# Moving a mixture-of-experts kernel's routing ahead of its shared network, with the expert weight splits on one engine

## The chip, the cores and the metric

The kernel runs on one core of a Trainium2 chip, as one program. The metric is the device time of an execution in microseconds (us), the median of several executions. Engines are named PE (TensorE), DVE (VectorE), ACT (ScalarE), POOL (GpSimd) and SP (SyncE, which here only issues DMAs). "PEld" is PE's weight load.

## What is computed

1024 tokens of 256 features go through a linear layer with a low-rank adapter and then through a mixture-of-experts block: 16 experts of inner width 176, four for each token, and a shared gated network of inner width 704.

```python
h = cond(x)                                            # x @ W.T plus a low-rank adapter chosen per batch entry
logits = h @ router_w.T                                # (1024, 16)
probs = softmax(logits)
top_vals, top_idx = top_k(probs, 4)
top_vals = top_vals / max(top_vals.sum(-1), 1e-09)
comb = zeros((N, E)).at[arange(N)[:, None], top_idx].add(top_vals)
g = einsum('nh,ehi->eni', h, w_gate); u = einsum('nh,ehi->eni', h, w_up)
y = einsum('eni,eih->enh', silu(g) * u, w_down)
routed = einsum('enh,ne->nh', y, comb)
shared = silu(h @ sh_gate) * (h @ sh_up) @ sh_down
out = x + routed + sigmoid(h @ sh_gate_w) * shared
```

## The kernel before

Everything is float32, done on PE as three products of a rounded "hi" part and a remainder "lo" part (hi hi, hi lo, lo hi). So each weight and each activation is first split: ACT copies the hi part, then DVE or POOL subtracts to get the lo part. The order on every engine is written out by hand, and semaphores join the engines.

**Stages.** First the adapted linear layer (`h_ps`, ACT copies `hT`, L638). Then the shared network in six chunks `f` of 128 inner columns (the last of 64), each in two halves `t` of 512 tokens. For a unit (f, t), PE's `gate_up` makes gate and up (12 matmuls, 6 for the last chunk, L1276), ACT takes the Silu (`gate_half`, L662), DVE multiplies (`multiply`, L896), ACT takes the hi part (`high_half`, L670), DVE the lo part (`low_part`, L904), and PE's `down` adds it into `acc` (6 matmuls, L1297). PE's loop over f interleaves gate_up of one unit with down of an earlier one (L1346 to L1366). ACT's loop is `chunk` (L734), DVE's is at L1044.

**Routing** is woven into that loop. PE makes the logits (`gates`, L1246), ACT copies them, PE transposes them to token rows (`transpose_logits`, L1256), DVE does the softmax behind the first units (`softmax`, L883), picks four experts (`choose`, L911; `weigh`, L920), and PE counts tokens per expert (`count`, L1312, at f = 2). From the counts DVE works out a slot for every (token, expert) pair (`place_experts`, L939; `place_pairs`, L948), builds one-hot tables of lane and tile (`one_hot`, L959, with half of the tile tables on POOL, `tile_hots`, L510), and PE turns them into the token number of every slot (`tabulate`, L1328, at f = 4). `take_tokens` (L970) then releases the gathers on POOL (`gather`, L550). `place_segments` (L977) and `mask_slots` (L996) make the tables that the routed part indexes with; they stand at f = 5.

**Expert weights.** ACT makes the hi parts of the 16 experts' gate and up weights between its units (`split_high`, L677, placed by `ACT_WITHIN` and `ACT_BEHIND`). The lo parts are shared between POOL (11 experts, L519) and DVE (5 experts, L1004, placed by `DVE_WITHIN` and `DVE_BEHIND`). POOL also makes the lo parts of the shared weights (`chunk_gate_up`, L496; `chunk_down`, L503), in an order written out at L527 to L548.

**Routed part.** 47 segments v, each one tile of 128 sorted slots with one expert: POOL gathers the rows, PE transposes them, `gate_up_seg` (L1402), `transpose_inner` (L1424), `down_seg` (L1433), and DVE sums into `y`. Segment 0 waits for the tables and for all 16 lo parts (L1409 to L1411). `transpose_shared` (L1368) brings the shared result to token rows before segment 1. POOL sends finished tiles to memory (`send`, L560). At the end the four rows of each token are read back and added to x.

Of the kernel before, what the change touches and what calls it, by code (L numbers as in the profile page):

```python
# [32 lines left out]
ALU = mybir.AluOpType  # L33
# [8 lines left out]
def adaln_moe_ffn(nc, x, adapter_idx, cond_w, cond_a, cond_b, scalings, router_w, w_gate, w_up,  # L42
# [34 lines left out]
    POOL_LOWS, DVE_LOWS = 11, 5  # L77
# [18 lines left out]
    with ExitStack() as ctx:  # L96
# [14 lines left out]
        with ExitStack() as hots:  # L111
            lane_hot = sb("lane_hot", [P, NT, TOP_K, P], BF16, at=hots)
# [37 lines left out]
        with ExitStack() as passing:  # L150
            sb("first_experts", [P, LATE, KD, 2 * I], at=passing)
            h_row = sb("h_row", [P, NT, D], at=passing)
            shifted = sb("shifted", [P, NT, E], at=passing)
            expd = sb("expd", [P, NT, E], at=passing)
            probs = sb("probs", [P, NT, E], at=passing)
            picked = sb("picked", [P, NT, E], at=passing)
        routed_gu_hi = sb("routed_gu_hi", [P, E, KD, 2 * I], F32R)
# [22 lines left out]
        token = sb("token", [P, NT, TOP_K])  # L180
# [5 lines left out]
        low_sign = sb("low_sign", [P, 1])  # L186
        top_w = sb("top_w", [P, NT, TOP_K])
# [10 lines left out]
        with ExitStack() as early:  # L198
            tile_hot = sb("tile_hot", [P, NT, TOP_K, TILES], FP16, at=early)
            mx = sb("mx", [P, NT], at=early)  # L200
            den = sb("den", [P, NT], at=early)
            rden = sb("rden", [P, NT], at=early)
            top = sb("top", [P, NT, 8], at=early)
# [3 lines left out]
            topsum = sb("topsum", [P, NT], at=early)  # L207
            rtop = sb("rtop", [P, NT], at=early)
# [4 lines left out]
            lane_f = sb("lane_f", [P, NT, TOP_K], at=early)  # L213
            tile_f = sb("tile_f", [P, NT, TOP_K], at=early)
            sb("behind_rows", [P, 24], at=early)
# [1288 lines left out]
```

## Time and profile before

| what | value |
|---|---|
| median of 3 runs | 249.62 us (245.6 to 252.22) |
| the profiled execution | 245.51 us, its span 243.6 us |
| mean granted TensorE clock | 0.901 |
| busy share of the span | PE 80%, PEld 66%, DVE 71%, ACT 47%, POOL 52% |

The profiled execution is 245.51 us long, of which the span of instructions is 243.6 us and 1.9 us lies around it. Times in the trace count from the start of the span. The shared network runs from about 21 to 98 us, the routed part from there to 218 us, and reading back and adding takes the rest. Busy shares are means over stages with different limits, so the stages are read one by one.

### The profile page before, as it was taken

The numbers are of one execution on the slowest core, as the hardware profiler recorded it, in microseconds if no ns is written. First come the engines' busy times: TensorE is split into PE (matmuls) and PEld (weight loads), VectorE is DVE, ScalarE is ACT, GpSimd is POOL, SyncE is SP. The second block draws the span as 40 slices with busy tenths as digits, with TensorE's granted clock in tenths as the row PEclk, the third lists the DMA queues.
The fourth block names the chain that finished last, engine by engine and source line by source line (L and its number), as shares of the span: only waits on it lengthen the run. The fifth ranks groups of instructions, "written<-read, shape, count | busy, mean of one in ns | idle before, by whom it ended". The sixth has DMA issues, their size and how long they took to land.

```text
span 243.6 us, 4128 instructions
## 1 busy us (share of the span) xinstructions
PE 195.4 (80%) x1069; PEld 160.7 (66%) x1069; DVE 173.7 (71%) x462; ACT 114.4 (47%) x282; POOL 126.1 (52%) x145
## 2 busy tenths in 40 slices
PE   6899999799977836999999997797799999980000
PEld 6787777478754515898989886686588888860000
DVE  0583496888999794889999963554567777750893
ACT  2547998195742315277777653443453444410000
POOL 5003466688992980188888544757444444441000
PEclk9999999999997955599999999979999999995555
DMA  6999999980004210691212114234331111114972
GB/s 158 285 338 337 317 256 229 207 263 3 1 0 143 75 63 25 203 306 52 66 46 66 46 45 143 93 112 150 117 101 65 68 45 66 67 65 137 375 307 87
DMA packets 26142, 33.66 MB, mean 138 GB/s; under 512 B 4536, under 2 KB 21768, under 8 KB 25864
## 3 DMA queue, kind: packets, MB, share of 16 engines
q1 hardware_dynamic: 21568, 24.66, 34.2%
q0 software_dynamic: 3072, 8.39, 10.7%
q10 hardware_dynamic: 1480, 0.34, 0.7%
q8 instruction: 10, 0.16, 0.3%
q14 instruction: 12, 0.10, 0.1%
HBM read 22.91 MB, written 6.29 MB: 120 GB/s over the span
## 4 chain that ended last, share of the span: by engine, by line
POOL 24%; issue 24%; DVE 20%; PE 14%; DMA 7%; ACT 7%; ACTq 1%; POOLq 0%; SPq 0%; DVEq 0%
POOL picks L565 12%; POOL rows L556 9%; PE acc L1175 6%; POOL down_lo L572 4%; DVE x_sb L1156 4%; DVE inner_lo L907 3%; DMA pick_sb<-picks 3%; DVE lane_hot L963 3%; DMA router_sb<-in_L_ffn_router_w_dram 3%; DVE silu L901 2%; DVE routed_gu_lo L1009 2%; PE up_ps L1175 2%; ACT routed_gu_hi L684 2%; ACT inner_hi L674 2%; DVE tile_hot L966 2%
## 5 line engine op out<-in xcount | busy, mean ns | idle before, releaser
L565 POOL DMA_INDIRECT picks<-y,slot_dest x32 | 32.0, 1000 | 38.1 <-DVE y L1123 34.3
L556 POOL DMA_INDIRECT rows<-h_rows,slot_token x32 | 32.5, 1014 | 25.2 <-PE up_ps L1389 11.2
L1032 DVE TENSOR_TENSOR hg_lo<-hs,hg_hi 128x256 fp32r<-128x256 f32 x47 | 25.9, 550 | 11.7 <-issue 7.3
L1419 PE MATMUL gate_ps<-routed_gu_hi,hg_hi 128*128 x94 | 28.0, 381 | 5.3 <-ACT hg_hi L730 5.0
L1123 DVE SCALAR_TENSOR_TENSOR y<-acc,weights,y 128x256 f32 x47 | 22.5, 479 | 8.1 <-PE acc L1457 3.6
L786 ACT ACTIVATE r_silu<-gate_ps 128x176 f32<-128x176 f32 x47 | 14.9, 317 | 28.4 <-PE gate_ps L1419 18.3
L524 POOL TENSOR_TENSOR routed_gu_lo<-routed_gu,routed_gu_hi 128x704 fp32r<-128x704 f32 x11 | 19.2, 1753 | 11.7 <-ACT routed_gu_hi L684 11.7
L709 ACT ACTIVATE hs<-up_ps 128x256 f32<-128x256 f32 x32 | 12.3, 384 | 25.5 <-PE up_ps L1389 20.6
L1419 PE MATMUL gate_ps<-routed_gu_hi,hg_lo 128*128 x94 | 23.3, 330 | 0.0
L1419 PE MATMUL gate_ps<-routed_gu_lo,hg_hi 128*128 x94 | 23.1, 328 | 0.0
L730 ACT ACTIVATE hg_hi<-hs 128x256 fp32r x47 | 19.4, 412 | 2.5 <-PE gate_ps L1419 0.6
L1094 DVE TENSOR_TENSOR innerT_lo<-acc,innerT_hi 128x256 fp32r<-128x256 f32 x47 | 19.4, 413 | 1.5 <-ACT innerT_hi L793 1.2
L1419 PEld LDWEIGHTS gate_ps<-routed_gu_hi,hg_hi 128*128 128x128 f32 x94 | 14.8, 198 | 8.3 <-issue 6.2
L1084 DVE TENSOR_TENSOR r_inner<-gate_ps,r_silu 128x112 f32<-128x112 f32 x47 | 12.7, 270 | 10.3 <-ACT r_silu L786 8.9
L793 ACT ACTIVATE innerT_hi<-acc 128x256 fp32r<-128x256 f32 x47 | 18.1, 385 | 3.4 <-PE acc L1430 3.3
L1389 PE MATMUL up_ps<-ident,rows 128*128 128x128 f32 x64 | 14.8, 316 | 5.5 <-DMA rows<-h_rows,slot_token 5.3
L674 ACT ACTIVATE inner_hi<-silu 128x512 fp32r<-128x512 f32 (+1 forms) x12 | 7.6, 631 | 24.9 <-DVE silu L901 24.9
L1156 DVE SCALAR_TENSOR_TENSOR x_sb<-pick_sb,top_w,x_sb 128x256 f32<-128x256 f32 x32 | 13.3, 480 | 7.1 <-DMA pick_sb<-picks 6.9
L1457 PE MATMUL acc<-down_hi,innerT_hi 112*128 x47 | 17.3, 368 | 1.2 <-ACT innerT_hi L793 1.2
L1457 PE MATMUL acc<-down_pair,innerT_lo 64*128 x47 | 18.1, 385 | 0.0
L500 POOL TENSOR_TENSOR shared_gu_lo<-shared_gu,gu_hi 128x256 fp32r<-128x256 f32 x10 | 9.4, 960 | 15.8 <-ACT gu_hi L618 15.8
L1419 PEld LDWEIGHTS gate_ps<-routed_gu_lo,hg_hi 128*128 128x128 f32 x94 | 16.9, 195 | 0.0
(202 smaller groups left out, 513.9 us busy)
## 6 DMA issues: line engine op xcount, KB each, us to landing
pick_sb<-picks SPq DMA_DIRECT2D x8, 512.0 KB, 7.7
routed_gu<-in_L_ffn_w_gate_dram SPq DMA_DIRECT2D x8, 352.0 KB, 5.2
routed_gu<-in_L_ffn_w_up_dram SPq DMA_DIRECT2D x8, 352.0 KB, 7.1
down_short<-in_L_ffn_w_down_dram SPq DMA_DIRECT2D x2, 1024.0 KB, 18.2
y<-zeros SPq DMA_DIRECT2D x2, 1024.0 KB
down_w<-in_L_ffn_w_down_dram SPq DMA_DIRECT2D x1, 1792.0 KB, 14.7
y<-zeros SPq DMA_DIRECT2D x12, 128.0 KB
x_sb<-in_x_dram SPq DMA_DIRECT2D x2, 512.0 KB, 6.2
```

The lines of the kernel that those rows point to most:

```text
L524: nc.gpsimd.tensor_tensor(lo, raw, f32(hi), ALU.subtract).then_inc(routed_lo_pool, 1)
L556: nc.gpsimd.indirect_dma_start(rows[:, t % ROWS, :], None, h_rows, bass.IndirectOffsetOnAxis(ap=slot_token[:, t:t + 1], axis=0)).then_inc( ...
L565: nc.gpsimd.indirect_dma_start(picks, bass.IndirectOffsetOnAxis(ap=slot_dest[:, t:t + 1], axis=0), y[:, t % RING, :], None).then_inc(sent[ ...
L730: nc.scalar.activation(hg_hi[:, v % 2, :, :].rearrange("p k s -> p (k s)"), hs[:, bass.ds(ring[v], 1), :, :].rearrange("p o k s -> p (o k ...
L793: nc.scalar.activation(innerT_hi[:, v % 2, :, :].rearrange("p q s -> p (q s)"), innerT_ps[v % 2][:, 0:2 * P], ACT.Copy).then_inc(innerT_hi ...
L1032: nc.vector.tensor_tensor(hg_lo[:, v % 2, :, :].rearrange("p k s -> p (k s)"), hs[:, bass.ds(ring[v], 1), :, :].rearrange("p o k s -> p (o ...
L1094: nc.vector.tensor_tensor(innerT_lo[:, v % 2, :, :].rearrange("p q s -> p (q s)"), innerT_ps[v % 2][:, 0:2 * P], f32(innerT_hi[:, v % 2, : ...
L1123: nc.vector.scalar_tensor_tensor(out=at, in0=y_ps[v % 2][:, 0:D], scalar=weights[:].rearrange("p t e -> p (t e)")[:, bass.ds(weight[v], 1) ...
L1156: ins = nc.vector.scalar_tensor_tensor(out=x_sb[:, n, :], in0=pick_sb[:, k, n, :], scalar=top_w[:, n, k:k + 1], in1=x_sb[:, n, :], op0=ALU ...
L1175: mm = nc.tensor.matmul(dst, w, m, start=first and j == 0, stop=last and j == len(terms) - 1)
L1419: mm = nc.tensor.matmul(rgu_ps[b][:, 0:2 * I], h[:, b, k, :], w[:, bass.ds(expert[v], 1), k, :].rearrange("p o c -> p (o c)"), start=n == ...
L1457: mm = nc.tensor.matmul(y_ps[b][:, 0:D], t, w, start=j == 0, stop=j == len(terms) - 1)
```

## The change

The routing moves ahead of the shared network. DVE takes the top four straight from the logits and works the softmax of the four out much later (at f = 4). The counts come at f = 0 and the token table at f = 2. Each quarter of the one-hot tables is three wide DVE instructions with broadcast operands, and POOL makes none. All 16 lo parts are POOL's; 12 of them stand before the first gathers, four behind. The first four tiles are gathered at once, segment v waits for lo parts v + 1 only, and `transpose_shared` stands behind segment 1's gate and up.

```diff
-    ACT_WITHIN = {(0, 0): (0, 1), (0, 1): (2, 3), (1, 0): (5,), (1, 1): (6,), (2, 0): (7,), (2, 1): (11,),
-                  (3, 0): (12,), (3, 1): (14,)}
-    ACT_BEHIND = {(0, 1): (4,), (2, 0): (8, 9, 10), (3, 0): (13,), (3, 1): (15,)}
-    DVE_WITHIN = {(0, 1): (2,), (4, 1): (12,), (5, 0): (14,)}
-    DVE_BEHIND = {(0, 0): (0,), (4, 0): (11,)}
+    ACT_WITHIN = {(0, 0): (0,), (0, 1): (2,), (1, 0): (4,), (1, 1): (6,), (2, 0): (8,), (2, 1): (10,),
+                  (4, 0): (12,), (4, 1): (14,)}
+    ACT_BEHIND = {(0, 0): (1,), (0, 1): (3,), (1, 0): (5,), (1, 1): (7,), (2, 0): (9,), (2, 1): (11,),
+                  (4, 0): (13,), (4, 1): (15,)}
...
+            for f, es in enumerate(((0, 1), (2, 3, 4), (5, 6, 7), (8, 9, 10, 11))):
+                chunk_gate_up(f)
+                chunk_down(f)
+                split_low(es)
             chunk_gate_up(4)
-            tile_hots((2, 4))
             chunk_down(4)
...
-            for t in range(2):
+            for t in range(ROWS):
                 gather(t)
-            split_low((13, 15))
+            chunk_gate_up(5)
+            chunk_down(5)
+            split_low(range(LATE, E))
             down_low(0)
...
+            copy_logits(0)
+            copy_logits(1)
+            high_parts(*shared_parts(1))
+            copy_row(0)
+            copy_row(1)
+            copy_row(2)
             for f in range(SHARED):
-                chunk(f, shared_parts(f + 1) if f + 1 < SHARED else None, P if f < SF else SR)
+                chunk(f, shared_parts(f + 1) if 0 < f < SF else None, P if f < SF else SR)
...
             def choose():
+                dve.wait_ge(tok_ready, 1)
+                tok = tok_ps[:, 0:NT * LG].rearrange("p (n e) -> p n e", e=LG)[:, :, 0:E]
                 for n in range(NT):
-                    last = nc.vector.max(top[:, n, :], probs[:, n, :])
+                    last = nc.vector.max(top[:, n, :], tok[:, n, :])
...
+            def one_hot(j):
                 dve.wait_ge(pool_step, 13)
-                for k in range(TOP_K):
-                    last = nc.vector.tensor_scalar(lane_hot[:, n, k, :], lanes[:], lane_f[:, n, k:k + 1], None,
-                                                   ALU.is_equal)
...
+                w = NT * TOP_K // 4
+                at = slice(j * w, (j + 1) * w)
+                nc.vector.tensor_tensor(lane_hot[:, at, :], lanes[:].unsqueeze(1).to_broadcast([P, w, P]),
+                                        lane_f[:, at].unsqueeze(2).to_broadcast([P, w, P]), ALU.is_equal)
+                step(nc.vector.tensor_tensor(tile_hot[:, at, :], tiles[:].unsqueeze(1).to_broadcast([P, w, TILES]),
+                                             tile_f[:, at].unsqueeze(2).to_broadcast([P, w, TILES]), ALU.is_equal))
+                nc.vector.tensor_tensor(tile_hot[:, at, :], tile_hot[:, at, :],
+                                        token[:, at].unsqueeze(2).to_broadcast([P, w, TILES]),
+                                        ALU.mult).then_inc(hot_done, 1)
...
-            between = {(0, 1): [softmax], (2, 0): [take_counts], (4, 1): [take_tokens], (SF, 1): [mask_slots]}
-            behind = {(0, 1): [choose], (1, 0): [weigh], (2, 0): [place_experts], (2, 1): [place_pairs],
-                      (5, 0): [place_segments]}
-            lanes_between = {(3, 0): (0,), (3, 1): (3,), (4, 0): (6, 7)}
-            lanes_behind = {(3, 0): (1, 2), (3, 1): (4, 5)}
+            choose()
+            weigh()
+            between = {(0, 1): [take_counts, place_experts], (2, 1): [take_tokens], (3, 0): [place_segments],
+                       (3, 1): [mask_slots], (4, 0): [softmax]}
+            behind = {(0, 1): [place_pairs], (2, 1): [shift]}
+            hots_between = {(1, 1): 1, (2, 0): 3}
+            hots_behind = {(1, 0): 0, (1, 1): 2}
...
             gates(0)
+            gates(1)
+            pe.wait_ge(hT_done, NH * KD)
+            transpose_h(0)
+            transpose_logits()
+            transpose_h(1)
+            transpose_h(2)
             gate_up(0, 0, slot_of(0))
-            gates(1)
+            transpose_h(3)
             gate_up(0, 1, slot_of(0))
-            transpose_logits()
-            pe.wait_ge(hT_done, NH * KD)
-            transpose_h()
+            pe.wait_ge(logit_copied, 1)
+            count()
             for f in range(1, SHARED):
...
-                if f == SF:
+                if f == 3:
                     pe.wait_ge(token_done, 1)
                 gate_up(f, 0, slot_of(f), short)
...
                 gate_up(f, 1, slot_of(f), short)
-                if f == SF - 1:
+                if f == 2:
                     pe.wait_ge(inner_done, unit_of(f, 0) + 1)
                     tabulate()
...
-                if v == 0:
-                    pe.wait_ge(routed_lo_pool, POOL_LOWS)
-                    pe.wait_ge(routed_lo_dve, DVE_LOWS)
+                if v < E:
+                    pe.wait_ge(routed_lo_done, v + 1)
```

ACT gains `keep_logits`, a copy of the logits out of PSUM that waits for the picks, and its hi parts from expert 12 on wait for the late softmax. DVE gains `shift` (two subtractions of the largest logit, behind unit (2, 1)).

## Rows read from the trace of the kernel before

**Rows 1.** Stretches: busy us (instructions) of PE, PEld, DVE, ACT, POOL; clock; DMA.

```profile
71.00:76.00 5.00, 1.72 (x35) 1.43 (x33) 5.00 (x14) 1.61 (x5) 2.60 (x4) 1.00 0.00 0
76.00:80.00 4.00, 4.00 (x11) 2.73 (x11) 2.77 (x6) 1.58 (x2) 1.58 (x1) 0.57 0.82 264
84.00:93.30 9.30, 1.97 (x5) 0.79 (x4) 8.28 (x21) 2.12 (x4) 6.29 (x6) 0.62 0.18 56
93.30:104.20 10.90, 10.89 (x42) 9.47 (x43) 6.87 (x16) 3.56 (x10) 1.62 (x2) 0.54 0.42 130
104.20:137.00 32.80, 32.80 (x214) 28.84 (x212) 31.97 (x84) 24.61 (x73) 27.64 (x30) 1.00 0.32 98
```

**Rows 2.** Timeline of PE: start, us, line, matmuls, out<-in, shapes, count.

```profile
30.55 1.53 PE L1272 MATMUL acc<-ident,hT 128*128 128x128 f32 x12
...
54.48 0.63 PE L1175 MATMUL gate_ps<-hT_hi,gu_hi 128*128 128x512 f32 x2
...
57.27 0.39 PE L1175 MATMUL acc<-inner_hi,dn_hi 128*128 128x512 f32 x1
...
58.65 0.63 PE L1175 MATMUL gate_ps<-hT_hi,gu_hi 128*128 128x512 f32 x2
...
104.22 0.57 PE L1419 MATMUL gate_ps<-routed_gu_hi,hg_hi 128*128 x2
```

**Rows 3.** Waits between 20 and 103 us: who waited for whom, total, times, longest.

```profile
PE gate_ps L1419 <- ACT hg_hi L730: 5.0, 1, 5.0
```

**Rows 4.** Timeline of ACT: copies of h, an expert's hi part, an inner hi part.

```profile
22.84 1.20 ACT L638 ACTIVATE hT<-acc 128x512 f32<-128x512 f32 x2 [0.27 <-DVE hT_lo L877]
...
39.30 0.78 ACT L684 ACTIVATE routed_gu_hi<-routed_gu 128x704 fp32r<-128x704 f32 x1
...
47.99 0.63 ACT L674 ACTIVATE inner_hi<-silu 128x512 fp32r<-128x512 f32 x1 [5.01 <-DVE silu L901]
```

**Rows 5.** Timeline of DVE: lo parts and a short cast.

```profile
40.93 1.50 DVE L907 TENSOR_TENSOR inner_lo<-silu,inner_hi 128x512 fp32r<-128x512 f32 x1 [0.70 <-ACT inner_hi L674]
...
48.65 0.69 DVE L907 TENSOR_TENSOR inner_lo<-silu,inner_hi 128x512 fp32r<-128x512 f32 x1 [0.70 <-ACT inner_hi L674]
...
57.89 0.84 DVE L953 CAST slot_i<-slot_k 128x32 int32<-128x32 f32 x1
...
81.36 3.95 DVE L1009 TENSOR_TENSOR routed_gu_lo<-routed_gu,routed_gu_hi 128x704 fp32r<-128x704 f32 x1
```

**Rows 6.** Timeline of POOL over the same stretches: lo parts of experts (L524) and of shared weights (L500).

```profile
40.16 1.72 POOL L524 TENSOR_TENSOR routed_gu_lo<-routed_gu,routed_gu_hi 128x704 fp32r<-128x704 f32 x1 [2.02 <-ACT routed_gu_hi L684]
41.83 1.87 POOL L500 TENSOR_TENSOR shared_gu_lo<-shared_gu,gu_hi 128x256 fp32r<-128x256 f32 x2
...
56.54 2.15 POOL L524 TENSOR_TENSOR routed_gu_lo<-routed_gu,routed_gu_hi 128x704 fp32r<-128x704 f32 x1
...
81.15 3.37 POOL L524 TENSOR_TENSOR routed_gu_lo<-routed_gu,routed_gu_hi 128x704 fp32r<-128x704 f32 x2
```

**Rows 7.** Timeline of DVE: first and last pick, last step of weigh, segments' first and last.

```profile
36.45 0.70 DVE L914 MAX8 top<-probs 128x8 f32<-128x16 f32 x8
...
38.27 0.17 DVE L917 FIND_INDEX8 top_i<-top,probs 128x8 uint32<-128x16 f32 x1
...
42.35 0.72 DVE L922 CAST top_f<-top_i 128x64 f32<-128x64 uint32 x1
...
45.38 1.21 DVE L927 CAST picked_b<-picked 128x128 bf16<-128x128 f32 x1
...
86.36 0.15 DVE L979 CAST begin_i<-begin 1x16 int32<-1x16 f32 x1
...
89.65 0.19 DVE L993 SCALAR_TENSOR_TENSOR weight_of<-tile_of,segs 1x47 int32<-1x47 f32 x1
```

**Rows 8.** Groups of DVE instructions by shape: busy us, mean ns of one, idle before.

```profile
L963 DVE TENSOR_SCALAR lane_hot<-lanes,lane_f 128x128 bf16<-128x128 bf16 x32 | 10.0, 349 | 0.0
...
L999 DVE TENSOR_TENSOR reached<-slots,begin 128x544 bf16<-128x544 f32 x1 | 0.7, 725 | 0.1
```

More of the change, by code:

```diff
@@ L179, in adaln_moe_ffn @@
         tiles = sb("tiles", [P, TILES], FP16)
-        token = sb("token", [P, NT, TOP_K])
+        token = sb("token", [P, NT * TOP_K], FP16)
         slots = sb("slots", [P, TILES])
@@ L508, in chunk_down @@
                 last.then_inc(wdn_lo_done, 1)
-            def tile_hots(tiles_of):
-                for n in tiles_of:
-                    pool.wait_ge(tile_f_done, 1)
-                    for k in range(TOP_K):
-                        last = nc.gpsimd.tensor_scalar(tile_hot[:, n, k, :], tiles[:], tile_f[:, n, k:k + 1],
-                                                       token[:, n, k:k + 1], ALU.is_equal, ALU.mult)
-                    last.then_inc(tile_hot_done, 1)
             def split_low(experts_of):
@@ L1328, in tabulate @@
             def tabulate():
-                for n in range(NT):
-                    pe.wait_ge(hot_done, n + 1)
-                    if n % 2 == 0:
-                        pe.wait_ge(tile_hot_done, n // 2 + 1)
-                    for k in range(TOP_K):
-                        mm = nc.tensor.matmul(token_ps[:, 0:TILES], lane_hot[:, n, k, :], tile_hot[:, n, k, :],
-                                              start=n == 0 and k == 0, stop=n == NT - 1 and k == TOP_K - 1)
+                pairs = NT * TOP_K
+                for i in range(pairs):
+                    pe.wait_ge(hot_done, i * 4 // pairs + 1)
+                    mm = nc.tensor.matmul(token_ps[:, 0:TILES], lane_hot[:, i, :], tile_hot[:, i, :],
+                                          start=i == 0, stop=i == pairs - 1)
                 mm.then_inc(token_ready, 1)
             gates(0)
+            gates(1)
[4 more added lines that the diff above has]
+            transpose_h(2)
             gate_up(0, 0, slot_of(0))
-            gates(1)
+            transpose_h(3)
             gate_up(0, 1, slot_of(0))
-            transpose_logits()
-            pe.wait_ge(hT_done, NH * KD)
-            transpose_h()
+            pe.wait_ge(logit_copied, 1)
+            count()
             for f in range(1, SHARED):
                 short = f == SF
-                rows_f = SR if short else P
-                if f == SF:
+                if f == 3:
                     pe.wait_ge(token_done, 1)
                 gate_up(f, 0, slot_of(f), short)
-                if f == 2:
-                    pe.wait_ge(inner_done, unit_of(f, 0))
-                    count()
                 if f == 1:
                     pe.wait_ge(hrow_copied, NT // 2)
+                    pe.wait_ge(count_copied, 1)
                     down(0, 0, slot_of(0), first=True)
                 down(f - 1, 1, slot_of(f - 1), first=f == 1)
+                gate_up(f, 1, slot_of(f), short)
                 if f == 2:
-                    pe.wait_ge(count_copied, 1)
-                gate_up(f, 1, slot_of(f), short)
-                if f == SF - 1:
                     pe.wait_ge(inner_done, unit_of(f, 0) + 1)
@@ L1471, in _ @@
                 gate_up_seg(v)
+                if v == 1:
+                    transpose_shared()
                 transpose_inner(v - 1)
```

188 lines of the change are left out of this document (76 added, 112 removed).

## The prediction

> **What bounds the kernel now.** I read the busy shares first, then the stretches, then the waits, and the timelines of PE, DVE, POOL and ACT last. No engine is full over the whole span, so the limit changes from stage to stage. In the routed part PE never rests: 32.80 us busy of 32.80 [rows 1]. The change leaves that loop alone, so only the start of it can move. Segment 2's first matmul stands at 104.22 us [rows 2]; I call it the mark. What follows the mark takes 245.5 - 104.2 = 141.3 us and I carry it over unchanged.
>
> Ahead of the mark PE rests and runs slowly. Between 84 and 93.3 us it is busy for 1.97 us of 9.3 [rows 1]; the wait that ends last there is segment 0's for its hi part, 5.0 us [rows 3], and that part waits for the routing tables. From 93.3 to 104.2 us PE is busy throughout at a clock of 0.54, the lower of its two levels [rows 1]. Earlier, from 71 to 76 us, it waits for the one-hot tables, and the next 4 us run at 0.57 [rows 1].
>
> How much is that in all? A gate_up takes 57.27 - 54.48 = 2.79 us, a down 58.65 - 57.27 = 1.38 us, a transpose 1.53 / 12 = 0.13 us [rows 2]. The shared network is ten units of 4.17 us, and two short ones whose gate_up is half as long, 2 x 2.77: 47.2 us. The changed order issues from gates(1) to the mark also: gates(1), half a gate_up, 1.4; 24 transposes 3.1; 48 small matmuls for counts and tokens, at 1.72 / 35 = 0.05 [rows 1], 2.4; segments 0 and 1 without their down, 20 matmuls at 32.80 / 214 = 0.153 [rows 1], 3.1; six row transposes and 16 of the shared result 2.8. Sum 60.0 us. The same work stands in the kernel before, and its mark at 104.2 less 60.0 and less the start near 22.9 (where the second half's copies of h begin [rows 4]) leaves 21.3 us of rest and slow clock. That is all that the change can win.
>
> **The shared port.** One thing in the trace decides what it does win. The same DVE subtraction of 512 columns takes 0.69 us when POOL is idle and 1.50 us at 40.93 us [rows 5]. POOL's lo part of an expert then runs from 40.16 to 41.88 us [rows 6]: 41.88 and most of 0.69 make DVE's end at 42.43. So DVE waited until POOL's instruction was over. The short cast at 57.89 us takes 0.84 us [rows 5] where short steps take 0.17 [rows 7], and it ends with POOL's lo part at 56.54 + 2.15 = 58.69 us [rows 6]. POOL's wait is in that 2.15, against 1.72. The two take turns, one instruction each.
>
> **The change part by part.** DVE loses five experts' lo parts and POOL gains them, at 1.72 us each [rows 6], 8.6 us, for the tile tables it gives away. On DVE, a quarter of the lane tables is 8 x 128 = 1024 columns with two SBUF inputs. No row has that shape. From 0.69 us at 512 columns [rows 5] to 0.725 us at 544 [rows 8] a column costs about 1.1 ns, so I take 1.25 us, and 0.42 us for each of the two 256-column steps: 2.1 us a quarter, 8.4 us in all. The lane tables alone were 10.0 us before, waits included [rows 8]; so the tables cost DVE less, though each has to get the port three times a quarter. The lower bound is half the rate, 0.7 us for 1024 columns. By the Trainium skill (VectorE: DVE Perf Modes, section on the perf-mode tier table) a two-input operation on bf16 reaches at most twice the plain rate, where a one-input one reaches four times; that would favour the old form, and with its doubled rate the sum below would be some 2 us less. No run yet shows this form.
>
> Routing starts from the logits at 23.5 us (the first copy of h of the second half is done then [rows 4]): gates 1.4, a copy 0.6, transposes 1.0, so tokens' logits are there at 26.5. Picking takes 2.0 us (36.45 to 38.44 [rows 7]); weigh took 4.2 us (42.35 to 46.59 [rows 7]) beside POOL, and POOL is idle now, so 2.5: picks at 31.0. The late softmax costs the start nothing.
>
> Now the stalls of PE, each as the step that is late:
> 1. gate_up(1,0) waits for POOL's second shared lo part, behind experts 0 and 1. Expert 1's hi part comes after the first unit's multiply 0.69, hi part 0.63, a copy 0.6 and itself 0.78 [rows 4], at 33.6; its lo 1.72 and two shared ones at about 0.75 [rows 6], with two turns of DVE, end at 37.5. PE is through its queue at 34.6 (23.5 + 1.4 + 3.1 + 5.6 + 1.0). Stall 2.9 (least 2.4).
> 2. place_pairs is seven DVE steps in a row, some 2.4 us alone. POOL holds experts 2 to 4 ready by then, so three steps wait up to 1.7 us each. It starts behind the counts, place_experts and low_part(0,1), which end with POOL's shared parts at 38.2, and ends at 38.2 + 2.4 + 3 x 1.7 = 45.6. PE, at work again from 37.5, has by 45.9 done two gate_ups and two downs (8.4 us). Then it waits for multiply(1,0) and its hi part until 46.9, does that down by 48.3, and waits for chunk 2's hi part on ACT and its two lo parts on POOL until 50.2: 1.0 + 1.9 = 2.9 (least 0).
> 3. The tables' quarters 0 and 1 stand before low_part(1,1), for which down(1,1) waits. From 47.6 DVE has to do 4.2 us of tables, a multiply and a low_part of 0.7 each, and waits for a shared part twice (0.7) and for experts 5, 6 and 7 in turn (up to 1.7 each, 4.8 in all as the multiply covers some): 59.5. PE has done gate_up(2,0) and half the down by 54.0. Stall 5.5 (least 1.2: the 4.2 and 1.4 with no waits).
> 4. Quarter 3 ends 0.6 us behind gate_up(2,1); then the tokens' second short step waits for expert 8: 0.6 + 1.4 = 2.0 (least 1.0).
> 5. low_part(2,1) and shift's two steps take turns with experts 9 to 11, so multiply(3,0) comes 0.6 us late; then place_segments, 3.5 us (86.36 to 89.84 [rows 7]), stands ahead of low_part(3,0): 4.2 (least 1.5).
> 6. mask_slots, the late softmax, and at f = 5 ACT's queue (four hi parts of 0.78, the down weights) ahead of segment 0's hi part: an estimate of 3.0 (least 2.0).
> 7. A rest as long as stall 3 drops the clock, as after 71 to 76 us [rows 1]: 4 us at 0.57 lose 1.7, so 2.0 (least 0).
>
> Sum 22.5 us. The mark stands at 23.5 + 60.0 + 22.5 = 106.0 us, 1.8 later than before, so 245.5 + 1.8 = 247.3 us. With the least of each, 8.1 us, the mark is 91.6 and the time 232.9.
>
> Costed at nothing: four gathers at once, hidden behind f = 4 (POOL's queue reaches them at about 81 us); experts 12 to 15 behind them, 6.9 us, which with chunk 5 hold back the fifth gather to about 101 us, some 2 us before PE wants its rows. If that cover goes, each us late is one lost. The earlier x reload and h_row store on SP wait for nothing new.
>
> **The rivals.** Against the forecast (stalls move from behind the routing to in front of it, and eat the 21 us):
> A. *The port costs little.* If DVE mostly finds POOL idle, because ACT's hi parts come late, stalls 2 to 5 and 7 fall towards their least: 232.9 to 240, centre 236. For it: the rows show POOL waiting for ACT too (2.02 us [rows 6]). Against: every two-input or short DVE step beside a POOL lo part in these rows waited.
> B. *Slower: POOL keeps the port through a run of lo parts.* At 81.36 us one DVE subtraction took 3.95 us, through two POOL instructions back to back, 3.37 us [rows 5, 6]. In the new order experts 2 to 4, 5 to 7 and 8 to 11 stand in runs. Five such double waits, in place_pairs and the tables, add 5 x 1.7 = 8.5 us: 256. From three on (5 us) it decides. Against: the other rows show turns.
> C. *The gain is hidden anyway*: the port is cheap, but the fifth gather is late, and the mark waits for POOL at about 100: 241. I count it with A's upper end.
>
> **How the numbers follow.** The recorded execution, 245.5, is at the low end of the runs (median 249.62, 245.6 to 252.22), so my sum is low by up to 4 us against a median and I do not add that. Forecast 0.43, with its own range 241 to 252; A and C 0.34; B 0.23. The time is 247. The range leaves out A's lower half and B's upper half, each about 0.1: 235 to 255. A difference of 2%, 5 us, is about what a measurement of this kernel can tell from none. Faster by over 2%: A, C and a little of the forecast, 0.36; within 2%: 0.42; slower: most of B, 0.22.
>
> **What would show it.** Tokens' picks near 31 us and the token table near 66; POOL's first gather near 81 instead of 78; PE rests before gate_up(1,0), down(1,1) and down(3,0); short DVE steps of 1 to 1.9 us beside POOL's 1.7; lane-table quarters of 1.25 us where alone; the mark at 106, and 141 us behind it. I am wrong if place_pairs takes under 3.5 us, if down(1,1) follows gate_up(2,0) without a rest, or if the time behind the mark changes.

## The result, and the profile after it

The kernel after takes 257.25 us in the median (254.62 to 259.29, 10 runs), the kernel before 246.79 us (245.39 to 252.22, 10 runs) beside it on the same chip: a ratio of 1.0401, 95% interval 1.0345 to 1.0457. It is slower by 4%, and outside the range on record. The profiled execution took 256.16 us, with a span of 254.3 us and a mean granted clock of 0.896. Some executions of every kernel come out one or two per cent longer: the medians here and below take them in, the ratios leave them out.

First the stretches of after that answer to [rows 1]: the end of the shared network, a stretch around the longest rest, the two first segments, and the routed part from segment 2 on. Columns: busy us (instructions) of PE, PEld, DVE, ACT and POOL, then the granted clock, the DMA share and GB/s.

```profile
76.80:86.70 9.90, 9.52 (x42) 7.35 (x41) 5.51 (x14) 7.34 (x13) 3.32 (x5) 1.00 0.18 53
86.70:94.70 8.00, 1.76 (x8) 0.88 (x6) 7.45 (x2) 2.60 (x4) 7.96 (x6) 0.85 0.00 0
94.70:111.30 16.60, 15.64 (x59) 12.12 (x60) 7.07 (x15) 7.24 (x16) 5.05 (x6) 0.66 0.27 84
111.30:153.00 41.70, 40.16 (x257) 34.88 (x255) 40.26 (x108) 28.76 (x84) 28.14 (x30) 1.00 0.28 88
```

From 86.7 to 94.7 us PE is busy for 1.76 us of 8.0; before, its emptiest stretch stood at 84 to 93.3 [rows 1]. DVE and POOL are full in that stretch, with two and six instructions. The stretch behind it runs at a clock of 0.66. PE's longer waits between 36 and 110 us say what it stood for (its timeline, with the wait in brackets):

```profile
36.80 0.73 PE L1154 MATMUL gate_ps<-hT_hi,gu_hi 128*128 128x512 f32 x2 [2.81 <-POOL shared_gu_lo L497]
...
48.83 0.73 PE L1154 MATMUL gate_ps<-hT_hi,gu_hi 128*128 128x512 f32 x2 [0.51 <-POOL shared_gu_lo L497]
...
56.88 1.22 PE L1154 MATMUL acc<-inner_lo,dn_hi 128*128 128x512 f32 x2 [4.09 <-DVE inner_lo L897]
...
65.36 0.73 PE L1154 MATMUL gate_ps<-hT_hi,gu_hi 128*128 128x512 f32 x2 [0.53 <-DVE slot_token L963]
...
76.21 0.74 PE L1154 MATMUL acc<-inner_lo,dn_hi 128*128 128x512 f32 x2 [2.71 <-DVE inner_lo L897]
...
94.67 1.22 PE L1154 MATMUL acc<-inner_lo,dn_hi 128*128 128x512 f32 x2 [6.24 <-DVE inner_lo L897]
111.34 0.57 PE L1396 MATMUL gate_ps<-routed_gu_hi,hg_hi 128*128 x2
...
113.77 0.59 PE L1396 MATMUL gate_ps<-routed_gu_hi,hg_lo 128*128 x2 [1.54 <-DVE hg_lo L1014]
```

The first five are the waits that the prediction numbered 1 to 5, each shorter than written there or as long. The sixth, 6.24 us at the low part of down(4,1), has no number in it. It waits for one DVE instruction:

```profile
84.15 0.69 DVE L897 TENSOR_TENSOR inner_lo<-silu,inner_hi 128x512 fp32r<-128x512 f32 x1 [1.46 <-ACT inner_hi L652]
...
87.22 7.39 DVE L897 TENSOR_TENSOR inner_lo<-silu,inner_hi 128x512 fp32r<-128x512 f32 x1 [0.75 <-ACT inner_hi L652]
```

```profile
62.87 0.74 POOL L504 TENSOR_TENSOR shared_d_lo<-shared_d,dn_hi 128x256 fp32r<-128x256 f32 x1 [0.54 <-ACT dn_hi L738]
63.56 7.29 POOL L512 TENSOR_TENSOR routed_gu_lo<-routed_gu,routed_gu_hi 128x704 fp32r<-128x704 f32 x4
...
86.75 0.74 POOL L504 TENSOR_TENSOR shared_d_lo<-shared_d,dn_hi 64x256 fp32r<-64x256 f32 x1 [1.15 <-ACT dn_hi L738]
87.45 6.57 POOL L512 TENSOR_TENSOR routed_gu_lo<-routed_gu,routed_gu_hi 128x704 fp32r<-128x704 f32 x4
93.97 1.23 POOL L544 TENSOR_TENSOR down_lo<-down_w,down_hi 112x256 fp32r<-112x256 f32 x1
```

The lo part of one half took 0.69 us at 84.15, that of the next, of the same shape, 7.39 us at 87.22, as POOL goes through a 64x256 subtraction and the lo parts of experts 12 to 15. The four took 6.57 us, 1.64 each: POOL did not let DVE in once. I call such a wait of DVE, through several instructions of POOL, a stand. Compare POOL's earlier run of four, experts 8 to 11 at 63.56: 7.29 us, 1.82 each, with these DVE instructions beside it:

```profile
63.61 1.69 DVE L963 TENSOR_SCALAR slot_token<-slot_dest 128x32 uint32<-128x32 uint32 x1
65.22 0.68 DVE L897 TENSOR_TENSOR inner_lo<-silu,inner_hi 128x512 fp32r<-128x512 f32 x1
65.82 1.78 DVE L866 TENSOR_TENSOR shifted<-logit,top 128x128 f32<-128x128 f32 x1
67.53 1.70 DVE L868 TENSOR_TENSOR shifted<-top 128x32 f32<-128x32 f32 x1
```

There the token step and the two of shift (which take 0.18, 0.28 and 0.18 us where nothing disturbs them) waited for one part of an expert each, and each got in behind it. So in the one run DVE had its turns and in the other it had none. Why?

### The profile page after: what moved, and what is told of

Its sections match the earlier page's. It is cut to its first block, busy times and chain, and to the rows that moved or that the text cites. A ratio compares the mean times of both kernels' runs of the same rounds, so it can differ in the third digit from the quotient of the medians.

```text
span 254.3 us, 4087 instructions
## 1 busy us (share of the span) xinstructions
PE 199.2 (78%) x1069; PEld 163.0 (64%) x1069; DVE 177.8 (70%) x421; ACT 116.2 (46%) x283; POOL 125.4 (49%) x134
## 4 chain that ended last, share of the span: by engine, by line
PE 29%; DVE 23%; issue 21%; POOL 14%; DMA 6%; ACT 4%; ACTq 0%; SPq 0%; POOLq 0%; DVEq 0%
POOL picks L537 10%; PE gate_ps L1396 7%; PE acc L1154 6%; PE acc L1434 6%; DVE inner_lo L897 4%; DVE x_sb L1135 3%; PE up_ps L1367 3%; DMA router_sb<-in_L_ffn_router_w_dram 3%; POOL rows L528 3%; DMA pick_sb<-picks 3%; DVE silu L891 2%; DVE lane_hot L951 2%; PE up_ps L1154 2%; PE gate_ps L1154 2%; DVE tile_hot L953 1%
## 5 line engine op out<-in xcount | busy, mean ns | idle before, releaser
L528 POOL DMA_INDIRECT rows<-h_rows,slot_token x32 | 30.9, 967 | 23.8 <-PE up_ps L1367 14.6
L512 POOL TENSOR_TENSOR routed_gu_lo<-routed_gu,routed_gu_hi 128x704 fp32r<-128x704 f32 x16 | 29.1, 1839 | 12.3 <-ACT routed_gu_hi L663 12.3
L1014 DVE TENSOR_TENSOR hg_lo<-hs,hg_hi 128x256 fp32r<-128x256 f32 x47 | 26.7, 567 | 10.0 <-issue 5.4
L1396 PE MATMUL gate_ps<-routed_gu_hi,hg_hi 128*128 x94 | 28.1, 381 | 1.1 <-ACT hg_hi L709 1.0
L897 DVE TENSOR_TENSOR inner_lo<-silu,inner_hi 128x512 fp32r<-128x512 f32 (+1 forms) x12 | 16.9, 1409 | 5.1 <-ACT inner_hi L652 5.0
L1154 PE MATMUL acc<-inner_lo,dn_hi 128*128 128x512 f32 (+1 forms) x24 | 9.2, 470 | 13.0 <-DVE inner_lo L897 13.0
L1396 PEld LDWEIGHTS gate_ps<-routed_gu_hi,hg_lo 128*128 128x128 f32 x94 | 17.2, 197 | 1.8 <-DVE hg_lo L1014 1.8
```

The source lines that it names most:

```text
L512: nc.gpsimd.tensor_tensor(lo, raw, f32(hi), ALU.subtract).then_inc(routed_lo_done, 1)
L528: nc.gpsimd.indirect_dma_start(rows[:, t % ROWS, :], None, h_rows, bass.IndirectOffsetOnAxis(ap=slot_token[:, t:t + 1], axis=0)).then_inc( ...
L897: nc.vector.tensor_tensor(inner_lo[0:rows, t, :], inner[0:rows, t, :], f32(inner_hi[0:rows, t, :]), ALU.subtract).then_inc(inner_lo_done, 1)
L1014: nc.vector.tensor_tensor(hg_lo[:, v % 2, :, :].rearrange("p k s -> p (k s)"), hs[:, bass.ds(ring[v], 1), :, :].rearrange("p o k s -> p (o ...
L1154: mm = nc.tensor.matmul(dst, w, m, start=first and j == 0, stop=last and j == len(terms) - 1)
L1396: mm = nc.tensor.matmul(rgu_ps[b][:, 0:2 * I], h[:, b, k, :], w[:, bass.ds(expert[v], 1), k, :].rearrange("p o c -> p (o c)"), start=n == ...
```

## What set POOL's two runs apart

**One wait.** POOL waits for the end of its 64x256 subtraction ahead of the run.

```diff
+            pool.wait_ge(wdn_lo_done, SHARED)
             split_low(range(LATE, E))
```

> The changed kernel with one wait more on POOL: ahead of the lo parts of experts 12 to 15 it waits for the end of its own 64x256 subtraction. It then takes at most 2.5 us (0.69 and one expert part of 1.64), down(4,1) rests at most 1.5 us instead of 6.24, and the kernel comes to 249 to 252 us. Rival 'no pause': POOL lets VectorE in only where it pauses itself, the wait stands ahead of the run and changes nothing inside it: 7.4 us again, and 256 to 258 us. Rival 'not the cause': the long subtraction becomes short and the time stays at 256 to 258, since the chain has something else to wait for.

```profile
90.78 0.81 DVE L898 TENSOR_TENSOR inner_lo<-silu,inner_hi 128x512 fp32r<-128x512 f32 x1 [0.74 <-ACT inner_hi L653]
...
94.35 1.01 DVE L898 TENSOR_TENSOR inner_lo<-silu,inner_hi 64x512 fp32r<-64x512 f32 x1 [0.70 <-ACT inner_hi L653]
...
96.67 0.79 DVE L898 TENSOR_TENSOR inner_lo<-silu,inner_hi 64x512 fp32r<-64x512 f32 x1 [0.70 <-ACT inner_hi L653]
```

```profile
90.31 0.73 POOL L504 TENSOR_TENSOR shared_d_lo<-shared_d,dn_hi 64x256 fp32r<-64x256 f32 x1 [1.16 <-ACT dn_hi L739]
91.12 7.88 POOL L512 TENSOR_TENSOR routed_gu_lo<-routed_gu,routed_gu_hi 128x704 fp32r<-128x704 f32 x4
```

248.63 us; ratio to the kernel before 1.0008 (0.9967 to 1.0049) against 1.0401: the whole loss is gone with one wait. The lo part at 90.78 got in at the wait itself, as it ends at 91.59 and POOL's run begins at 91.12; it does not tell the theories apart. The lo parts at 94.35 and 96.67 do: 1.01 and 0.79 us, and the run takes 7.88 us in place of 6.57. So the turns are back inside a run that has no wait of its own, as in the run at 63.56 of after, and "no pause" falls. "Not the cause" falls by the time. The execution profiled here is the longest of ten (252.48 us); with the same wait, the one of the kernel with the four small subtractions below (249.3 us) has 0.81, 1.00 and 0.80 us for these three.

**A wait ahead of each part.** The same ahead of each of the four.

```diff
-            split_low(range(LATE, E))
+            pool.wait_ge(wdn_lo_done, SHARED)
+            for e in range(LATE, E):
+                split_low((e,))
+                pool.wait_ge(routed_lo_done, e + 1)
```

> The changed kernel with a wait on POOL for the end of its own previous instruction ahead of each of the lo parts of experts 12 to 15 (four waits). 'Out of step' and 'no pause' both expect turns here: VectorE's subtraction of half (4,1) takes at most 2.5 us, the kernel 249 to 252 us. It tells them apart only together with the run with one wait. 'Not the cause': 256 to 258 us although the subtraction is short.

247.9 us, ratio 1.0007 (0.9972 to 1.0041): as with one wait. More than one adds nothing.

**Two of the four back on DVE.** POOL makes 13 and 15, DVE 12 and 14.

```diff
-            split_low(range(LATE, E))
+            split_low((13, 15))
...
-                       (3, 1): [mask_slots], (4, 0): [softmax]}
+                       (3, 1): [mask_slots], (4, 0): [softmax], (4, 1): [lambda: low_on_dve(12)], (5, 0): [lambda: low_on_dve(14)]}
...
```

> One part of the change undone: of the last four experts POOL makes the lo parts of 13 and 15 only, VectorE those of 12 (between its product and its lo part of half (4,1)) and 14 (the same in half (5,0)), as before. If turns are lost in POOL's run of any length, VectorE stands through two parts (3.4 us) and then does its own 1.0 us: 12's instruction of about 4.4 us and the lo part behind it come 1 to 2 us earlier than in the changed kernel: 255 to 257 us. If two parts are short enough, or turns are taken, 251 to 254.

```profile
87.08 0.88 DVE L1025 TENSOR_TENSOR routed_gu_lo<-routed_gu,routed_gu_hi 128x704 fp32r<-128x704 f32 x1
87.91 4.46 DVE L898 TENSOR_TENSOR inner_lo<-silu,inner_hi 128x512 fp32r<-128x512 f32 x1
```

```profile
87.44 1.12 POOL L505 TENSOR_TENSOR shared_d_lo<-shared_d,dn_hi 64x256 fp32r<-64x256 f32 x1 [1.16 <-ACT dn_hi L739]
88.52 3.30 POOL L513 TENSOR_TENSOR routed_gu_lo<-routed_gu,routed_gu_hi 128x704 fp32r<-128x704 f32 x2
91.79 1.17 POOL L545 TENSOR_TENSOR down_lo<-down_w,down_hi 112x256 fp32r<-112x256 f32 x1
```

The lo part again stands through POOL's whole run, 4.46 us: the rest of the 64x256 instruction and two parts. It ends at 92.37 us, so that its own 0.69 us begin about where the run ends (91.82), and down_lo behind it waits for it (1.17 us, where it takes 0.74 undisturbed). A short run behind the 64x256 instruction gives no turn either. The four runs took 251.53 us (the profiled one), 255.68, 256.99 and 258.24 beside 247.6 of the kernel before; by how much it is slower, and why three of the four are as slow as after, is left open.

**The cause put in elsewhere.** Four subtractions over 64 partitions, 64x12 each into a scratch tile, ahead of the run 8 to 11 of the kernel with one wait.

```diff
...
                 chunk_down(f)
+                if f == 3:
+                    for j in range(4):
+                        nc.gpsimd.tensor_tensor(half[0:SR, j * 12:j * 12 + 12], ident[0:SR, 0:12], ident[0:SR, 0:12], ALU.subtract)
                 split_low(es)
```

> The kernel with one wait (248.6 us), and the suspected cause put in at a second place: behind POOL's lo part of chunk 3 stand four tiny subtractions over 64 of the 128 partitions (64x12 each, into a scratch tile), directly ahead of its run of experts 8 to 11, which in the changed kernel gave VectorE a turn after every part (63.56 to 70.85). 'Out of step' expects that VectorE's next instruction on that port, the 1.69 us of take_tokens or the first one of shift, stands until the whole run is over, 5.5 to 7.5 us; gate_up(3,0) waits for take_tokens if it is that one (3 to 5 us on the kernel: 251 to 255 us), else place_segments and down(3,0) come later by 2 to 4 us (250 to 253). The rival (what runs ahead of the run doesn't matter): turns as before, no VectorE instruction above 2.2 us there, 247 to 249.5 us.

```profile
63.16 0.70 POOL L521 TENSOR_TENSOR half<-ident 64x12 f32<-64x12 f32 x4
63.82 6.63 POOL L513 TENSOR_TENSOR routed_gu_lo<-routed_gu,routed_gu_hi 128x704 fp32r<-128x704 f32 x4
```

```profile
63.22 0.18 DVE L968 TENSOR_SCALAR slot_token<-slot_dest 128x32 uint32<-128x32 uint32 x1
63.78 7.22 DVE L902 TENSOR_TENSOR inner_lo<-silu,inner_hi 128x512 fp32r<-128x512 f32 x1 [0.39 <-ACT inner_hi L657]
70.93 0.28 DVE L871 TENSOR_TENSOR shifted<-logit,top 128x128 f32<-128x128 f32 x1
71.13 0.18 DVE L873 TENSOR_TENSOR shifted<-top 128x32 f32<-128x32 f32 x1
```

The run that gave turns now gives none: DVE's lo part of half (2,1) stands for 7.22 us through all four, and POOL needs 6.63 us for them in place of 7.29. 0.70 us of work over half the partitions in front of a run are enough to take the turns away. That four small instructions over all partitions would not do it was not run; but in after the single instructions ahead of the two runs took 0.74 us each and differ in their partitions, 128 at 62.87 (turns) and 64 at 86.75 (none). My price for it was wrong: ratio 1.0014 (0.9965 to 1.0063), no loss against the kernel with one wait. The token step had slipped in just ahead (0.18 us at 63.22), and what DVE does behind the run then goes undisturbed, 0.28 and 0.18 us for shift in place of 1.78 and 1.70. In turns DVE had got no more than three steps and a lo part through the same 7 us. PE's wait moved: 3.54 us at the low part of down(2,1) in place of 2.73 at that of down(3,0). A stand costs what PE waits longer, and DVE's queue behind it can make that up.

**Gathers do it too.** In the kernel before, the row that I read as a double wait (3.95 us through two parts, [rows 5, 6]) stood behind two gathers. A memset over all partitions and a wait for it go between.

```diff
...
+            nc.gpsimd.memset(pause[:], 0.0).then_inc(paused, 1)
+            pool.wait_ge(paused, 1)
             split_low((13, 15))
```

> The kernel before, with one small memset over all partitions on POOL and a wait for its end between its two gathers and the lo parts of experts 13 and 15, where VectorE's lo part of expert 12 stood through both (3.95 us). 'Out of step', with gathers as a second thing that does it: the 3.95 fall to 2.6 us or less (0.88 and at most one part of 1.64). If gathers leave POOL in step: 3.9 again. On the kernel 0 to 1.5 us less either way, within its spread: 246 to 248 us.

```profile
80.98 0.12 POOL L579 MEMSET pause<- 128x1 f32 x1
81.18 4.41 POOL L526 TENSOR_TENSOR routed_gu_lo<-routed_gu,routed_gu_hi 128x704 fp32r<-128x704 f32 x2
```

```profile
81.07 0.88 DVE L1013 TENSOR_TENSOR routed_gu_lo<-routed_gu,routed_gu_hi 128x704 fp32r<-128x704 f32 x1
81.87 2.18 DVE L911 TENSOR_TENSOR inner_lo<-silu,inner_hi 64x512 fp32r<-64x512 f32 x1
83.98 1.65 DVE L983 CAST begin_i<-begin 1x16 int32<-1x16 f32 x1
```

The two parts take 4.41 us in place of 3.37 [rows 6]. DVE's lo part of expert 12, which took 3.95 us, gets in at the wait and takes 0.88; the next two steps have a turn each, 2.18 us behind the first part and 1.65 behind the second. 247.94 us, ratio 0.9924 (0.987 to 0.9978). So the kernel before had the same stand, and its row was there to be read. Which of the two, the memset or the wait, gives the turns back was not tried apart.

## What else the sum had wrong, and what can be won

**The four parts in the segment loop** at segments 3, 5, 7 and 9 instead of behind chunk 5.

```diff
-            split_low(range(LATE, E))
...
+                if v in (3, 5, 7, 9):
+                    split_low((LATE + (v - 3) // 2,))
```

> The changed kernel with the lo parts of experts 12 to 15 taken out of POOL's order behind chunk 5 and put into the segment loop, one each at segments 3, 5, 7 and 9 (they are needed from segment 12 on). Theory that the run stands in VectorE's way: no expert part is on POOL while VectorE makes the lo part of half (4,1), it takes 0.69 to 1.1 us, down(4,1) follows without a rest (6.24 us before), the half clock behind that rest goes with it (some 2 us), and the first segment starts 7 to 8 us earlier, near 94; the kernel 248 to 250 us, or 1 to 3 us more if the four parts stand in the way of VectorE's instructions of segments 3 to 9 (0.41 us each, four of a segment). Rival 'not the cause': the first segment stays within 2 us of 101.9 and the kernel within 255 to 258.

255.57 us, ratio 1.03 (1.023 to 1.037). The stand is gone and segment 0 starts at 96.62 us, 5.3 earlier; but segments 3 to 15 take 35.8 us instead of 28.2. PE's waits there, totals, times and longest:

```profile
PE gate_ps L1397 <- DVE hg_lo L1015: 6.0, 5, 1.5
```

In the loop DVE is busy for 27.65 us of 28.1 without the parts (the kernel with a wait for each, 109.5 to 137.6 us). What one more part of POOL takes from it, PE waits for in this loop.

This trace also bounds the rule of what takes the turns away:

```profile
89.22 0.73 POOL L504 TENSOR_TENSOR shared_d_lo<-shared_d,dn_hi 64x256 fp32r<-64x256 f32 x1 [1.16 <-ACT dn_hi L739]
89.92 1.24 POOL L544 TENSOR_TENSOR down_lo<-down_w,down_hi 112x256 fp32r<-112x256 f32 x1
...
118.73 1.70 POOL L512 TENSOR_TENSOR routed_gu_lo<-routed_gu,routed_gu_hi 128x704 fp32r<-128x704 f32 x1
```

```profile
89.70 0.86 DVE L898 TENSOR_TENSOR inner_lo<-silu,inner_hi 128x512 fp32r<-128x512 f32 x1 [0.75 <-ACT inner_hi L653]
...
115.84 0.92 DVE L1015 TENSOR_TENSOR hg_lo<-hs,hg_hi 128x256 fp32r<-128x256 f32 x1
...
118.19 2.55 DVE L1015 TENSOR_TENSOR hg_lo<-hs,hg_hi 128x256 fp32r<-128x256 f32 x1
```

Behind the same 64x256 instruction, with only a down_lo to follow, DVE got in at once (0.86 us). Behind a gather it got in ahead of a down_lo (0.92 us), but not ahead of an expert's part: hg_lo, 0.41 us undisturbed, takes 2.55 to 2.68 us beside each of the four. So a gather or half the partitions take the turns away only where a long instruction follows. That agrees with the theory, in which the part of POOL that is ahead has done a short one before the rest is through, and it means that a wait ahead of each of these parts might have helped, which was not tried. I had expected 248 to 253 us.

**Stall 1 alone**: POOL's chunk 1 ahead of experts 0 and 1, in the kernel with one wait.

```diff
-            for f, es in enumerate(((0, 1), (2, 3, 4), (5, 6, 7), (8, 9, 10, 11))):
+            for f, es in enumerate(((), (0, 1, 2, 3, 4), (5, 6, 7), (8, 9, 10, 11))):
```

> The kernel with one wait, with POOL's chunk 1 ahead of the lo parts of experts 0 and 1. Stall 1: gate_up(1,0) no longer waits for shared_gu_lo (2.81 us) and starts near 34.2 instead of 36.8. What comes through is bounded by what is late next: VectorE's place_pairs (37.2 to 42.2) and tables, which wait for count and not for that chunk. Theory that VectorE sets this stretch: 0 to 1.5 us, 247 to 249 us. Rival that PE does: 2.5 to 3 us, 245 to 246 us.

247.09 us beside 250.34 of the kernel before, ratio 0.9848 (0.9716 to 0.9979, four runs). PE's 2.81 us are gone, and segment 0 starts at 93.11 us against 95.29 with a wait for each; 2.2 us came through.

**Stall 3**, in the kernel with one wait: once by the order on DVE (quarter 1 behind the lo part, with chunk 1 first) and once by keeping POOL off (experts 5 to 7 wait for the last quarter).

```diff
-            hots_between = {(1, 1): 1, (2, 0): 3}
-            hots_behind = {(1, 0): 0, (1, 1): 2}
+            hots_between = {(2, 0): (3,)}
+            hots_behind = {(1, 0): (0,), (1, 1): (1, 2)}
```

> The kernel with one wait and chunk 1 first; POOL's order stays, but VectorE makes quarter 1 of the tables behind the lo part of half (1,1) instead of ahead of it. Stall 3 taken at its word, the quarter ahead of the lo part is what down(1,1) waits for: the wait of 3.8 us goes. Theory that VectorE with its turns is the bound there, whatever the order: tabulate still ends near 60, because the tables are as late as before, and the first segment moves by less than 1 us from 93.1. Rival: the 3.8 us come through, first segment at 89 to 90.

```diff
-            for f, es in enumerate(((0, 1), (2, 3, 4), (5, 6, 7), (8, 9, 10, 11))):
+            for f, es in enumerate(((0, 1), (2, 3, 4), (5, 6), (7, 8, 9, 10, 11))):
...
+                if f == 2:
+                    pool.wait_ge(hot_done, 4)
```

> The kernel with one wait, with POOL kept off the port while VectorE makes the tables' quarters: the lo parts of experts 5, 6 and 7 wait for the last quarter (5 and 6 ahead of chunk 3, 7 to 11 behind it). Theory that the turns with experts 5 to 7 set stall 3: quarter 1 takes about 2.1 us (1.21 + 0.42 + 0.42, as quarter 2 alone) instead of 5.8, the low part of down(1,1) starts near 53 instead of 56.9 and tabulate ends near 58.5 instead of 62.4; 3 to 4 us come through: 244 to 246 us. Rival: POOL's parts, later, stand in the way of take_tokens, shift and place_segments instead (eight parts behind 57 us instead of four) and take 2 to 4 us back: 247 to 249.

With the quarter behind the lo part, the wait of 3.8 us at down(1,1) is gone, and two new ones stand at tabulate, 3.40 us for DVE's product and 1.57 for the last quarter; segment 0 is at 93.91 against 93.11, ratio 1.0001 (0.9944 to 1.0057). With POOL kept off, a quarter takes 1.21 + 0.41 + 0.42 us and the wait is 0.30, but chunk 3, now behind experts 5 and 6 on POOL, holds gate_up(3,0) for 3.9 us, and down(3,0) waits 3.9 in place of 2.7: segment 0 at 95.98, ratio 1.0056 (1.0008 to 1.0105), and not the 244 to 246 us that I expected. So the turns are what made stall 3, not the order; and a wait that is taken away there comes back at the next thing that POOL or DVE owes PE.

**POOL's order for both**: chunk 1 first, experts 5 to 7 behind chunk 3, 8 to 11 behind the gathers (with the memset and its wait), 12 to 15 behind the one wait.

```diff
-            for f, es in enumerate(((0, 1), (2, 3, 4), (5, 6, 7), (8, 9, 10, 11))):
+            for f, es in enumerate(((), (0, 1, 2, 3, 4), (), (5, 6, 7), ())):
...
+            nc.gpsimd.memset(pause[:], 0.0).then_inc(paused, 1)
+            pool.wait_ge(paused, 1)
+            split_low((8, 9, 10, 11))
...
+            pool.wait_ge(wdn_lo_done, SHARED)
             split_low(range(LATE, E))
```

> The kernel with one wait and chunk 1 ahead of experts 0 and 1, with POOL's order changed so that no expert part runs while VectorE makes the tables and none stands ahead of a shared chunk: 5 to 7 go behind chunk 3, 8 to 11 behind the four gathers, with a tiny memset and a wait for it between (gathers, like an instruction over 64 partitions, leave POOL out of step: in the kernel before, VectorE stood 3.95 us behind two gathers, and with such a pause there 2.18 and 1.65 us in turns). Theory that the turns in f = 1 and 2 set the pace of VectorE, and it that of PE: the tables end near 52 to 54 instead of 59.4 with chunk 1 first alone, the low part of down(1,1) rests under 1 us instead of 3.8, gate_up(3,0) does not wait for chunk 3, the first segment starts at 87 to 90 instead of 93.1, and the time is 1 to 3 % under the kernel before. Rival: the high parts on ACT, or the parts 8 to 11 in the way of the softmax at 77 to 85, take it back: first segment 92 to 95, within 1 % of chunk 1 first.

```profile
PE gate_ps L1158 <- POOL short_lo L499: 3.5, 1, 3.5
PE acc L1158 <- ACT inner_hi L656: 2.9, 2, 1.9
PE gate_ps L1158 <- DVE slot_token L967: 1.7, 1, 1.7
PE gate_ps L1158 <- POOL shared_gu_lo L499: 1.6, 1, 1.6
```

244.77 us beside 249.38, ratio 0.9839 (0.9741 to 0.9936); segment 0 at 91.75 us. The tables end at 55.1 us, 4.3 us earlier than with chunk 1 first alone; most of that is lost again to the 3.5 us for chunk 5's lo part, now behind experts 8 to 11. Moving hg_lo of segment 2 ahead of the eight additions as well gives nothing that can be told apart:

```diff
             inner_seg(0)
+            low_hg(2)
             add_shared(0)
...
-                if v + 1 < SEGS:
+                if 1 < v < SEGS - 1:
                     low_hg(v + 1)
```

> The same, and VectorE makes hg_lo of segment 2 ahead of the eight additions of the shared part (3.2 us) instead of behind them. Theory that the eight additions ahead of it made the gap between segments 2 and 3 (4.3 us against 2.35 before, with a PE wait of 1.54 for hg_lo): segment 3 starts 1 to 2 us earlier after segment 0 (some 12.5 us instead of 14) and the kernel is 1 to 2 us under the one without it. Rival: transpose_inner(0) then waits for the additions in its place and the distance from segment 0 to 3 stays at 14 us.

0.9855 (0.9767 to 0.9943). The wait for hg_lo is gone, one of 1.0 us comes before an inner transpose, and from segment 0 to 3 it is 13.15 us in place of 13.75.

**The three waits of that trace taken as well** (8 and 9 ahead of chunk 5, 10 and 11 behind it; experts 5 to 7 behind the token step; expert 12's hi part behind inner_hi):

```diff
-                  (4, 0): (12,), (4, 1): (14,)}
+                  (4, 1): (14,)}
...
-                  (4, 0): (13,), (4, 1): (15,)}
+                  (4, 0): (12, 13), (4, 1): (15,)}
...
+                if f == 3:
+                    pool.wait_ge(token_done, 1)
...
-            split_low((8, 9, 10, 11))
+            split_low((8, 9))
...
-            split_low(range(LATE, E))
+            split_low(range(10, E))
```

> The kernel with POOL's order changed (no expert part beside the tables), with three more steps at the waits that its trace shows: PE's 3.50 us for short_lo of chunk 5 (only experts 8 and 9 ahead of that chunk, 10 and 11 behind it), 1.7 us for take_tokens, which took its turn behind expert 5 (experts 5 to 7 wait for it), 1.9 us for inner_hi of half (4,0), behind ACT's high part of expert 12, which waits for the softmax (that part goes behind inner_hi). If these waits were all on the path, the first segment starts near 86 instead of 91.75 and the time is 3 to 4 % under the kernel before. Rival: what they gave falls to the run of six parts from 10 to 15 now in VectorE's way at 79 to 90 (a turn each, 0.5 to 1.6 us), or to the fetches that fill the tiles behind the first segment: first segment 88 to 91, 1.5 to 2.5 % under the kernel before.

242.9 us (241.39 to 245.57) beside 247.15, ratio 0.9827 (0.9779 to 0.9875). The profiled execution took 245.57 us, the longest of them, and has segment 0 at 90.4: the rival's figure, not the 86 of all three waits. It is faster than both kernels, by 1.7% and, by the two ratios, 5.5%; that it beats the order with the three waits left in (0.9839) is not shown.

## Why the prediction was wrong, point by point

**The step that failed** is the rule drawn under "The shared port": "The two take turns, one instruction each." It held for the runs behind an instruction over all partitions or behind a wait, and for no run of experts' parts behind half the partitions or a gather. The row against it was used for rival B alone, as "two POOL instructions back to back", and B looked for stands at experts 2 to 11. Experts 12 to 15 were costed at nothing, and stall 6 held no wait for the port. Measured: 7.39 us on DVE, 6.24 on PE. With one wait, the 4% are gone. B's mechanism was right, its place and its condition (any run back to back) were wrong. That its 256 us is near the 257.25 measured is luck: it adds five double waits at experts 2 to 11, where none came (the longest DVE step there took 2.14 us).

**Stalls 1 to 5** were 2.9, 2.9, 5.5, 2.0 and 4.2, sum 17.5 us; measured 2.81, 0.9 (0.51 and 0.4 for an inner_hi), 4.09, 0.53 and 2.71, sum 11.0. (The 0.75 us of a shared lo part in stall 1 is not what [rows 6] show, 1.87 us for two; it made no difference there.) The port was cheaper here than written, as rival A had it: place_pairs took 4.96 us (37.22 to 42.18), where the sum had 38.2 to 45.6. By the sum's own terms the work ahead of gate_up(4,0) is 1.4 + 3.1 + 2.4, eight gate_ups and seven downs, 38.9 us, and it starts at 23.5 + 38.9 + 17.5 + 2.0 = 81.9 us; it started at 76.79.

**Stall 6** was marked an estimate, 3.0. From gate_up(4,0) to the mark the sum has 106.0 - 81.9 = 24.1 us; after took 111.34 - 76.79 = 34.55, and the kernel with a wait for each 105.21 - 77.16 = 28.05. Of the 10.4 us too much, 6.5 are the stand. The other 4 are mostly the clock, of which stall 7 had only the fall behind the tables, and not the rests, which were 2.3 us (25.73 busy of 28.05): in that kernel the 9.9 us from 95.3 to 105.2 run at 0.66 and lose 3.4 us, as the 10.9 us ahead of the old mark ran at 0.54 [rows 1]. That the mark then stands at 105.21, near the 106.0 on record, is two errors that cancel, 5 us too late up to gate_up(4,0) and 4 us short behind it.

**The time behind the mark** was carried over as 141.3 us and is 256.16 - 111.34 = 144.8. Segment 3 follows segment 2 by 4.29 us where it was 2.35, since the eight additions now stand between; but segments 0 to 3 together take 13.70 us against 13.26, so that this only moves a gap. Segments 19 to 31, with gathers and sends mixed, take 39.55 us against 36.97. That is spread: over all profiles here with this loop unchanged it lies between 36.88 (a wait for each) and 40.08 (before, with the pause).

**Right**: picks at 30.9 us (31 expected), the token table at 65.3 (66), PE's rests before gate_up(1,0), down(1,1) and down(3,0), lane tables of 1.21 us (1.25). At the plain rate, then: the doubled rate that the Trainium skill gives for such operations on bf16 (VectorE: DVE Perf Modes, the perf-mode tier table) did not show, with the lane numbers broadcast along a step of zero. The first gather came at 74.8, not 81, and the fifth at 99.66 did not set the end.

## What to carry to other kernels

Before you count on turns between GpSimd and VectorE, look at what stands directly ahead of a run of GpSimd instructions: an instruction over fewer partitions or a gather there can make the whole run one long lock, and one wait for GpSimd's own last instruction gave the turns back here. What that is worth depends on who waits for the VectorE instruction that stands: some 4% where down(4,1) waited, nothing where down(2,1) did. A row that breaks the rule drawn from the others (3.95 us through two instructions) deserves its own look at what came before it.

## What the runs showed of the hardware

- GpSimd's lock on the shared port is not always of one instruction. Behind an instruction over 64 partitions or an indirect gather, and with expert parts to follow, it lasted over two to five instructions (3.95, 4.46, 7.22 and 7.39 us on VectorE); behind one over all partitions, or a wait, 0.7 to 2.2 us. With a short instruction to follow it did not last (0.86 and 0.92 us).
- GpSimd itself is quicker so: 1.64 us a part without turns (6.57 / 4), 1.82 and 1.97 with them (7.29 / 4, 7.88 / 4).
- A bf16 comparison of 128x1024 with a broadcast operand took 1.21 us on VectorE where 512 f32 columns take 0.69: 1.0 ns for each column more, no doubled rate.
